# Scores of two graphs brought to all partitions by HBM instead of by products, new slots for the side steps, and one gather as fp32r products

## What was changed

Graphs 2 and 3 (FIRST_SPREAD = 2) have no pick products. GpSimd writes their whole scores into a third part of score_parts as well; one transpose turns the parts as before; ScalarE copies eight rows out (score_rows), SyncE stores them in HBM (8 KB) and loads them back broadcast to 128 partitions (score_bc, 1 MB for each graph), and VectorE multiplies by score_bc. All scores are evicted by ScalarE instead of VectorE. For graphs 1 to 3 VectorE makes the comparison of expert numbers that GpSimd made. The side steps have a table of slots each. The gate products and one half of the last graph's down sums move to the bank of the transposes, and the sums of the final check to a bank of the picks. Graph 1's gather is done with fp32r products: the map is copied as fp32r, z is split into a high part (ScalarE) and a low part (VectorE), and there are two products in place of each fp32 one.

```diff
-SCORE_PLACE = (7, 6, 6, 6)
-NORM_PLACE = (3, 2, 2, None)
-XT_PLACE = (6, 4, 4, None)
-XT_LOW_PLACE = (6, 5, 5, None)
+SLOTS = STEPS + DOWN_LAG
+NORM_AT = {2: ((1, 0),), 3: ((1, 1),), 11: ((2, 0), (2, 1)), 16: ((3, 0),), 17: ((3, 1),)}
+XT_AT = {5: 1, 13: 2, 19: 3}
+XT_LOW_AT = {5: 1, 13: 2, 19: 3}
+GATE_AT = {8: 1, 15: 2, 21: 3}
+TANH_AT = {9: 1, 16: 2, 22: 3}
+LOGITS_AT = {10: 1, 16: 2, 22: 3}
+DIFF_AT = {1: 0, 11: 1, 17: 2, 23: 3}
+SCORE_AT = {6: 0, 14: 1, 20: 2, 26: 3}
+FINISH_AT = {23: 0, 28: 1, 36: 2}
+CHECK_AT = 25
+FIRST_SPREAD = 2
+PICKED = FIRST_SPREAD * E
+ROW_AT = 64
-SQUARE_STEPS = (13, 14, 15, 16, 21, 22, 23, 24)
+SQUARE_STEPS = (12, 15, 18, 20, 21, 22, 23, 24)
...
+            def score_out(run, b):
+                k = b - FIRST_SPREAD
+                sp.wait_ge(score_rows_rdy, run * (B - FIRST_SPREAD) + k + 1)
+                sp.dma_start(score_hbm[b][:].rearrange("a (e n) -> (a e) n", e=E),
+                             score_rows[ROW_AT:ROW_AT + E, k, :]).then_inc(score_st[b], 16)
+                sp.wait_ge(score_st[b], 16 * (run + 1))
+                sp.dma_start(score_bc[:, k, :, :].rearrange("p e n -> p (e n)"),
+                             score_hbm[b][:].broadcast_to([P, E * N])).then_inc(score_bc_ld[b], 16)
...
-            pool.wait_ge(lidx_rdy, C * (nb + 1))
-            link(nc.gpsimd.tensor_copy(lidx_f[:, r, 0:2], lidx[:, r, 0:2]))
...
-            for k in range(2):
-                for t in range(C * b, C * b + C):
-                    link(nc.gpsimd.tensor_scalar(hit[:, k, t, :], expert_no[:], lidx_f[:, t, k:k + 1], prob[:, k, t:t + 1],
-                                                 ALU.is_equal, ALU.mult), k == 1 and t == C * b + C - 1)
...
+            pool.wait_ge(same_rdy, run * (B - 1) + b)
+            link(nc.gpsimd.tensor_tensor(pool_hit[:], pool_same[:, r, :, :],
+                                         pool_prob[:].rearrange("p t (k a) -> p t k a", a=1).broadcast_to([P, C, 2, E]), ALU.mult))
...
+            if b >= FIRST_SPREAD:
+                nc.gpsimd.tensor_copy(score_parts[:, r, ROW_PART, 0:E], score[:, r, :]).then_inc(score_rdy, 1)
...
+        def act_scores(act, run, b):
+            act.wait_ge(score_mm, run * B + b + 1)
+            if b >= FIRST_SPREAD:
+                nc.scalar.copy(score_rows[ROW_AT:ROW_AT + E, b - FIRST_SPREAD, :],
+                               bank[ROW_AT:ROW_AT + E, ROUTE, 0:N]).then_inc(score_rows_rdy, 1)
+            nc.scalar.copy(score_t[:, b, :], bank[:, ROUTE, 0:N]).then_inc(score_t_rdy, 1)
...
+            def z_high():
+                act.wait_ge(z_rdy, 2)
+                nc.scalar.copy(z1_hi[:], elu_exp[:, 1, :, :]).then_inc(z_hi_rdy, 1)
...
-                if PICK_LAG <= i < STEPS + PICK_LAG:
+                if PICK_LAG <= i < PICKED + PICK_LAG:
                     pe_pick(pe, run, i - PICK_LAG)
...
+                        if b == 0:
+                            mm = nc.tensor.matmul(dst, source0[:, j, part], elu_exp[:, b, j, :], start=(j == 0), stop=(j == C - 1))
+                        else:
+                            nc.tensor.matmul(dst, source1[:, j, part], z1_hi[:, j, :], start=(j == 0), stop=False)
+                            mm = nc.tensor.matmul(dst, source1[:, j, part], z1_lo[:, j, :], start=False, stop=(j == C - 1))
...
-        def dve_scores(dve, run, b):
-            dve.wait_ge(score_mm, run * B + b + 1)
-            nc.vector.tensor_copy(score_t[:, b, :], bank[:, ROUTE, 0:N]).then_inc(score_t_rdy, 1)
...
-            dve.wait_ge(pick_mm, n + 1)
+            if b < FIRST_SPREAD:
+                dve.wait_ge(pick_mm, run * PICKED + k + 1)
+            elif e == 0:
+                dve.wait_ge(score_bc_ld[b], 16 * (run + 1))
+            weight = bank[:, PICK[n % 2], 0:N] if b < FIRST_SPREAD else score_bc[:, b - FIRST_SPREAD, e, :]
...
-            nc.vector.tensor_tensor(hid[:, n % 2, :], act_out(n), bank[:, PICK[n % 2], 0:N],
-                                    ALU.mult).then_inc(hid_rdy, 1)
+            nc.vector.tensor_tensor(hid[:, n % 2, :], act_out(n), weight, ALU.mult).then_inc(hid_rdy, 1)
...
-            dve_experts(dve, 0, {0: [lambda: wdown_part(0)], 7: [lambda: wdown_part(1), lambda: gated(2)],
...
-                                 3 * E + 3: [check_peak_max], 3 * E + 5: [check_peaks_all], STEPS + 6: [check_flag]})
+            dve_experts(dve, 0, {0: [lambda: wdown_part(0)], 6: [lambda: wdown_part(1)], 7: [lambda: gated(2)],
...
+                                 CHECK_AT + 2: [check_peak_max], CHECK_AT + 4: [check_peaks_all], STEPS + 7: [check_flag]})
```

More of the change, by code:

```diff
@@ L112, in build @@
         onehot_t = sb("onehot_t", [P, FIRST_PICKED, C, N], BF16)
-        source = sb("source", [P, FIRST_PICKED, C, N])
+        source0, source1 = sb("source0", [P, C, N]), sb("source1", [P, C, N], F32R)
+        z1_hi, z1_lo = sb("z1_hi", [P, C, N], F32R), sb("z1_lo", [P, C, N], F32R)
         leader = sb("leader", [P, NT, 8], U32)
@@ L161, in build @@
         score_t = sb("score_t", [P, B, N], F32R)
+        score_rows = sb("score_rows", [P, B - FIRST_SPREAD, N])
+        score_bc = sb("score_bc", [P, B - FIRST_SPREAD, E, N])
+        score_hbm = {b: nc.dram_tensor(f"score_hbm{b}", [1, E * N], F32) for b in range(FIRST_SPREAD, B)}
         act_sb = sb("act_sb", [P, SILU_SLOTS, N])
@@ L197, in build @@
         XT, ROUTE, UP, PICK, DOWN = 0, 2, (4, 5), (1, 3), (6, 7)
+        CHECK = PICK[1]
         x_in = [sem(f"x_in{b}") for b in range(B)]
@@ L218, in build @@
         feat0_mm, neg0_rdy, exp0_rdy, h1_rdy = (sem(n) for n in ("feat0_mm", "neg0_rdy", "exp0_rdy", "h1_rdy"))
+        z_hi_rdy, z_lo_rdy = sem("z_hi_rdy"), sem("z_lo_rdy")
         feat1_mm, neg1_rdy, exp1_rdy, z_rdy, gather_mm, xa_rdy = (
@@ L233, in build @@
                              "score_step", "first_step", "score_rdy", "score_mm", "score_t_rdy"))
+        score_rows_rdy, lidx_f_rdy, same_rdy = sem("score_rows_rdy"), sem("lidx_f_rdy"), sem("same_rdy")
+        score_st, score_bc_ld = ({b: sem(f"{n}{b}") for b in range(FIRST_SPREAD, B)} for n in ("score_st", "score_bc_ld"))
         up_mm, pick_mm, silu_rdy, hid_rdy, hid_hi_rdy, hid_lo_rdy, down_mm, first_half_mm, out_rdy, stored = (
@@ L252, in build @@
         LOGIT_STEPS = 2 + C
-        SCORE_STEPS = 9
+        SCORE_STEPS = 5
+        ROW_PART = ROW_AT // 32
         FIRST_STEPS = 7
@@ L262, in act_out, with score_marks @@
             return act_sb[:, n % SILU_SLOTS, :]
+        def score_marks(run, b):
+            return 2 * (run * B + b + 1) + run * (B - FIRST_SPREAD) + max(0, b + 1 - FIRST_SPREAD)
         def down_sums(b, t):
-            return bank[:, UP[0], 0:D] if (b, t) == (B - 1, 1) else bank[:, DOWN[b % 2], t * D:(t + 1) * D]
+            return bank[:, XT, 0:D] if (b, t) == (B - 1, 1) else bank[:, DOWN[b % 2], t * D:(t + 1) * D]
         def turned_bank():
@@ L327, in _ @@
             sp.dma_start(a_sb[:], avec.rearrange("k h o -> h k o")).then_inc(check_ld, 16)
+            def score_out(run, b):
[6 more added lines that the diff above has]
+                             score_hbm[b][:].broadcast_to([P, E * N])).then_inc(score_bc_ld[b], 16)
+            score_out(0, 2)
+            score_out(0, 3)
             def store(run):
@@ L348, in general @@
                     sp.dma_start(ctxt_b, ctx_t[:, bass.ds(b * N, N)]).then_inc(g_graph_ld, 16)
+                for b in range(FIRST_SPREAD, B):
+                    score_out(1, b)
                 store(1)
@@ L469, in _ @@
             scores(pool, 0, 1)
-            row_power(pool, 0, 3)
             done = [0]
@@ L516, in check_lead @@
                 nc.gpsimd.tensor_scalar(good[:], lead[:], 0.0, None, ALU.is_gt).then_inc(good_rdy, 1)
+            row_power(pool, 0, 3)
             scores(pool, 0, 2)
+            scores(pool, 0, 3)
             check_rows()
-            scores(pool, 0, 3)
             check_bound()
@@ L535, in act_xt, with act_norm @@
             nc.scalar.copy(xt_hi[:, b, :, :], both(XT)).then_inc(xt_hi_rdy, 1)
-        def act_norm(act, run, b):
+        def act_norm(act, run, b, t):
             act.wait_ge(shift_rdy, run * B + b + 1)
-            for t in range(C):
-                nc.scalar.activation(xn[:, C * b + t, :], xa[:, C * b + t, :], ACT.Identity, bias=shift[:, C * b + t:C * b + t + 1],
-                                     scale=rstd[:, C * b + t:C * b + t + 1]).then_inc(xn2_rdy, 1)
+            nc.scalar.activation(xn[:, C * b + t, :], xa[:, C * b + t, :], ACT.Identity, bias=shift[:, C * b + t:C * b + t + 1],
+                                 scale=rstd[:, C * b + t:C * b + t + 1]).then_inc(xn2_rdy, 1)
         def act_gate(act, run, b):
@@ L568, in act_experts @@
             for i in range(STEPS + PICK_LAG):
-                b, e = i // E, i % E
                 if i < STEPS:
                     act_silu(act, run, i)
[L572 to L575, removed]
+                if i in TANH_AT:
+                    act_gate(act, run, TANH_AT[i])
+                if i in DIFF_AT:
```

(76 more changed lines are left out.)

30 lines of the change are left out of this document (13 added, 17 removed).

## The program it belongs to

```python
x = x + jnp.tanh(g_xattn[0]) * _L0_xattn_ref(ctx_512, _layernorm(x, axis=-1), ...)
x = x + jnp.tanh(g_ffn[0]) * _L0_ffn_ref(_layernorm(x, axis=-1), ...)

def gat_layer(x, adj, W, a_self, a_neigh, b):
    feat = jnp.einsum('nf,hfo->hno', x, W)
    ...
    e = e + MASK_VAL * (1.0 - adj)[None, :, :]
    alpha = jax.nn.softmax(e, axis=-1)
    out = jnp.einsum('hnm,hmo->hno', alpha, feat) + b[:, None, :]
    ...
    return jax.nn.elu(out)

def _L0_ffn_ref(x, Wg1, Wg2, Wup, bup, Wdown, bdown):
    ...
    logits = jnp.tanh(xt @ Wg1.T) @ Wg2.T
    _, top_idx = jax.lax.top_k(logits, K)            # K = 2 of E = 8
    top_scores = jax.nn.softmax(top_logits, axis=1)
    scores = jnp.zeros_like(logits).at[rows, top_idx].set(top_scores)
    up = jnp.einsum('td,ehd->teh', xt, Wup) + bup    # HE = 128 hidden, D = 256
    h = jax.nn.silu(up)
    down = jnp.einsum('teh,eoh->teo', h, Wdown) + bdown
    out = jnp.einsum('te,teo->to', scores, down)
```

## The kernel as it stood

| what | value |
|---|---|
| time, median of 3 runs | 91.03 us (90.33 to 91.17) |
| the profiled execution's own time | 89.88 us |
| its span | 88.0 us |
| PE busy | 79.7 us (91%), x587 |
| DVE busy | 66.2 us (75%), x214 |
| ACT busy | 52.3 us (59%), x125 |
| POOL busy | 42.2 us (48%), x95 |
| PE busy of 28 to 33 us | 3.67 of 5.00 us |
| PE busy of 44 to 73 us | all of 29.00 us |
| PE and DVE busy of 73 to 83 us | 9.72 and 8.20 of 10.00 us |

### Its profile

One profiled execution on the slowest core, in us unless ns is written; L12 is line 12 of the kernel. 1 busy time (PEld: TensorE's weight loads), 2 busy tenths in 40 slices (PEclk: granted clock), 3 DMA queues, 4 the chain that ended last, 5 costly groups with the idle time before them and its releaser, 6 DMA issues.

```text
span 88.0 us, 1904 instructions
## 1 busy us (share of the span) xinstructions
PE 79.7 (91%) x587; PEld 75.1 (85%) x587; DVE 66.2 (75%) x214; ACT 52.3 (59%) x125; POOL 42.2 (48%) x95
## 2 busy tenths in 40 slices
PE   4999999999998959999799999999999999999800
PEld 4988868978997939999699999999999999999600
DVE  4876998965799297999978599784368857898510
ACT  1429999765868642676975696878455545433100
POOL 7980858779766740429910019400876977000000
PEclk9999999999999999999999999999999999999999
DMA  1999728950380440000000000300000030003022
GB/s 35 271 277 385 320 19 335 417 194 7 119 252 26 119 117 2 0 0 11 4 0 0 0 7 0 123 0 0 0 7 0 16 103 0 0 0 119 4 81 64
DMA packets 4890, 7.56 MB, mean 86 GB/s; under 512 B 1258, under 2 KB 4044, under 8 KB 4492
## 3 DMA queue, kind: packets, MB, share of 16 engines
q1 hardware_dynamic: 4252, 5.54, 19.1%
q0 software_dynamic: 464, 1.59, 5.3%
q10 hardware_dynamic: 160, 0.26, 1.2%
HBM read 5.80 MB, written 1.59 MB: 84 GB/s over the span
## 4 chain that ended last, share of the span: by engine, by line
PE 59%; DVE 19%; issue 6%; ACT 5%; POOL 5%; DVEq 1%; POOLq 0%
PE bank L769 7%; PE bank L770 6%; PE bank L774 6%; PE bank L814 5%; PE bank L898 5%; PE bank L816 5%; PE bank L815 5%; DVE hid_lo L1118 5%; PE bank L919 4%; PE bank L925 3%; PE bank L789 3%; PE bank L887 2%; DVE h L1189 2%; POOL hit L383 2%; PE bank L722 2%
## 5 line engine op out<-in xcount | busy, mean ns | idle before, releaser
L556 ACT ACTIVATE act_sb<-bank,small_sb 128x256 f32<-128x256 f32 x32 | 14.9, 472 | 10.1 <-PE bank L774 9.6
L1110 DVE TENSOR_TENSOR hid<-act_sb,bank 128x256 f32<-128x256 f32 x32 | 13.4, 419 | 8.8 <-PE bank L789 7.3
L564 ACT CAST hid_hi<-hid 128x256 fp32r<-128x256 f32 x32 | 13.0, 407 | 10.9 <-DVE hid L1110 10.0
L814 PE MATMUL bank<-wdown_hi,hid_hi 128*128 128x256 f32 x64 | 18.4, 288 | 0.3 <-ACT hid_hi L564 0.3
L769 PE MATMUL bank<-xt_hi,wup_hi 128*128 128x256 f32 x64 | 17.8, 300 | 0.4 <-ACT act_sb L556 0.4
L816 PE MATMUL bank<-wdown_hi,hid_lo 128*128 128x256 f32 x64 | 18.1, 283 | 0.0
L815 PE MATMUL bank<-wdown_lo,hid_hi 128*128 128x256 f32 x64 | 18.0, 280 | 0.0
L770 PE MATMUL bank<-xt_hi,wup_lo 128*128 128x256 f32 x64 | 16.6, 281 | 0.0
L1118 DVE TENSOR_TENSOR hid_lo<-hid,hid_hi 128x256 fp32r<-128x256 f32 x32 | 13.4, 420 | 0.2
L774 PE MATMUL bank<-xt_lo,wup_hi 128*128 128x256 f32 x64 | 12.8, 281 | 0.0
L769 PEld LDWEIGHTS bank<-xt_hi,wup_hi 128*128 128x128 f32 x64 | 12.1, 188 | 0.7 <-ACT act_sb L556 0.6
(11 more groups left out here) (150 smaller groups left out, 170.1 us busy)
## 6 DMA issues: line engine op xcount, KB each, us to landing
x_sb<-in_x SPq DMA_DIRECT2D x4, 256.0 KB, 4.4
wup_sb<-in_wup SPq DMA_DIRECT2D x1, 1024.0 KB, 6.3
wdown_sb<-in_wdown SPq DMA_DIRECT2D x1, 1024.0 KB, 5.0
wdown_hi<-in_wdown POOLq DMA_DIRECT2D x1, 1024.0 KB, 6.1
out<-out_sb SPq DMA_DIRECT2D x3, 256.0 KB, 2.1
z_hbm<-elu_exp SPq DMA_DIRECT2D x2, 256.0 KB, 3.0
check_sb<-in_check_w SPq DMA_DIRECT2D x1, 320.0 KB
w_sb<-in_w SPq DMA_DIRECT2D x1, 256.0 KB, 4.7
```

What stands on the lines that cost most here:

```text
L556: nc.scalar.activation(act_out(n), bank[:, up_bank(n), 0:N], ACT.Silu, bias=bup_sb[:, k % E:k % E + 1]).then_inc(silu_rdy, 1)
L564: nc.scalar.copy(hid_hi[:, n % HID_SLOTS, :], hid[:, n % 2, :]).then_inc(hid_hi_rdy, 1)
L814: nc.tensor.matmul(dst, hid_hi[:, n % HID_SLOTS, part], wdown_hi[:, e, :], start=False, stop=False, skip_group_check=True)
L1110: nc.vector.tensor_tensor(hid[:, n % 2, :], act_out(n), bank[:, PICK[n % 2], 0:N], ALU.mult).then_inc(hid_rdy, 1)
```

## A guess before measuring

TensorE was taken as the limit from 44 us (1.55 us a slot), VectorE in the tail (0.89 us a step). 1.1 + 0.4 + 1.0 - 0.3 = 2.2 us off 91.03 gave 88.8 us, between 87.5 and 90.7.

## On the chip

The kernel now needs 4.4% less time.

The changed kernel took 87.77 us as the median of four executions (86.45 to 88.80), the kernel before 90.75 us with one more execution beside it (90.33 to 91.17). The ratio is 0.956, with a 95% interval of 0.945 to 0.967; it rests on the two shorter of the four executions, 86.45 and 87.13 us, as the other two, 88.40 and 88.80 us, lie more than 1.5% above the shortest, though the mean granted clock was alike in all four (0.986 to 0.991). The profiled execution took 87.13 us with a span of 85.3 us, against 89.88 and 88.0 us before. The kernel became faster by more than forecast: 3.0 us by the medians, about 4 us by the ratio, 2.7 us by the two profiles, where the forecast said 2.2 us.

What follows compares the result with a forecast made beforehand.

Steps and rivals of the forecast that it cites:

- the worth of the new slots ahead of step 17: Expert loop before step 17: two TensorE waits for scores shrink, 1.1 us for graph 0 and 0.4 us for graph 1.
- the trip by HBM: Scores of graphs 2 and 3: 7.4 us from transpose to use, losing 0.3 us at the tail's start, nothing in the middle.
- the picks: Sixteen picks of 0.12 us go: eight in slots 24 to 31 give 1.0 us, eight in the tail give nothing.
- The wait for graph 0's scores: TensorE's wait for score_t of graph 0: 1.1 us gone, as ScalarE evicts one slot earlier instead of VectorE.
- The scores of graph 1: TensorE's 0.5 us wait for GpSimd's parts: 0.4 us gone, as GpSimd's chain loses its cast and four comparisons.
- Picks and trip: Graphs 2 and 3: 1.0 us gained by picks in slots 24 to 31, 0.3 us lost at the tail's start.
- The tail at VectorE's pace: After the last up product: VectorE sets one step each 0.89 us, so removing eight picks there gains nothing.
- The gather counted as nothing: Graph 1's shorter gather: no gain, since TensorE only comes earlier to its wait for the first silu.
- The way to slower: Store and load 3 us longer delay silu and start the tail 3.3 us later: about 92.1 us; slower had chance 0.14.

## Afterwards

### Why the forecast had the direction and not the size

**The main cause.** The gain comes from the side steps that stand in the first eighteen slots of the expert loop, above all from one copy: the eviction of graph 0's transposed scores went from VectorE, where it stood behind two operations of 0.68 and 0.75 us, to ScalarE. That alone, put into the kernel before, gave 88.99 us against 91.02 us, and shortened the stage in which the first pick product waited from 3.19 to 1.83 us; the ratio, 0.983, makes it 1.5 us. With all side steps of slots 0 to 8 moved as in the change the kernel before took 88.82 us, and 1.93 us less from the first up products to the last. Undone in the changed kernel, the same side steps brought the first pick's wait of 1.3 us back. The full change took 2.54 us off the stages ahead of step 17, of 2.98 us in all between the two traces.

**The step that failed: the worth of the new slots ahead of step 17.** The forecast summed it as two waits of TensorE, 1.1 and 0.4 us, so 1.5 us; the stages, counted between the starts of the last up products of two steps, show 2.54 us, in the three parts that follow. A second step failed the other way: the trip by HBM, forecast to lose 0.3 us, lost 1.36 us in the trace of the changed kernel. These two misses, 1.04 and 1.06 us, cancel in that trace, so it is luck that the sum of 2.2 us came as near as it did to its 2.98 us; the 0.8 us left are the picks, worth 1.36 us instead of 1.0 us, and 0.44 us behind step 17 that other moved steps gave.

**The wait for graph 0's scores, forecast at 1.1 us: 1.46 us.** The figure was TensorE's idle time, which ends at modelled ends of matmuls. The queue of weight loads in the same trace of the kernel before shows the wait at its full length (total us, times, longest):

```profile
PEld bank L789 <- DVE score_t L1100: 1.3, 1, 1.3
PEld bank L729 <- POOL score_parts L394: 0.7, 1, 0.7
```

Measured by the stage from step 8 to step 9 it was 1.46 us (3.19 and 1.73 us), of which the eviction by ScalarE alone gave 1.36 us. Nor did one trace hold the whole price. Of the seven executions of before that ran beside the eviction's test, the two with a mean granted clock of 0.996 and 0.999 took 89.71 and 90.32 us, and the five at 0.966 to 0.981 took 90.97 to 92.25 us; with the eviction alone moved, four executions lay within 88.94 to 89.09 us. In the changed kernel with its first slots put back as before, the trace shows such a wait followed by three microseconds at 0.50 of the clock, in which 1.25 us were lost. The profiled execution of before had none of that, with 89.88 us where the median was 91.03 us. So it is likely that such stretches make up the rest between 2.0 us by the medians and 1.2 us by the trace from step 0 to step 31; but the fall itself was seen in one trace only, and of another kernel.

**Graph 0's slots ahead of that, forecast at nothing: 0.47 us.** The normalization of graph 1 stood as one piece of 1.08 us between two silus, and TensorE waited 0.57 us for the silu behind it (the weight loads' idle time in the trace of before). In two pieces in two slots, with the transposes a slot earlier, steps 0 to 8 took 6.90 us instead of 7.37 us; these moves were tried together, in the kernel before as in the changed one, so their shares are not shown. The forecast had no term for these steps.

**The scores of graph 1, forecast at 0.4 us: 0.61 us.** The whole wait went away; steps 9 to 17 took 12.81 us instead of 13.42 us. GpSimd's chain for these scores took about 2.5 us in the changed trace and 4.5 us before, as the forecast's mechanism has it. No run undid this part alone, so the cause is read from the two traces.

**Picks and trip, forecast at 1.0 - 0.3 = 0.7 us gained: nothing in the trace of the changed kernel.** With nobody waiting for the broadcast scores, steps 17 to 31 took 23.12 us, and with picks in place of the trip 23.93 us, so seven picks were worth 0.81 us there, and the tail took 10.08 instead of 10.63 us: together 1.36 us, where the forecast had 1.0 us. The trip took just that back. The forecast had 7.4 us from transpose to use; the trace had 8.6 and 8.8 us, as ScalarE took the rows over only after its hid_hi, and VectorE stood 0.88 us at graph 2 and 1.35 us at graph 3. Of that, 0.67 us showed in the middle, where the forecast had nothing, and 0.69 us in the tail, where it had 0.3 us. Multiplying by a ready tile took 86.04 us instead of 87.77 us; putting the picks back took 87.57 us. In another trace, that of the kernel with graph 1's gather in fp32 again, the store let the load go 0.94 us sooner and the trip cost 0.51 us. So this half of the change, the one with the most code, gave between nothing and 0.85 us by the traces, and the mistake there is in the other direction than that of the first slots.

**The tail at VectorE's pace: the pace right, the length not.** A step still takes 0.89 us, though eight pick products are gone from it. From step 31 to the last out_sb the tail took 10.89 us before and 10.77 us after, which hides two effects. Without picks VectorE enters the tail earlier: the hid of step 23 started 0.62 us after the last up products in the kernel before, where it waited for its pick product, and 0.99 us ahead of them in the changed kernel (start, us, engine, line, what, count, idle before and its releaser; the kernel before first):

```profile
72.88 0.42 DVE L1110 TENSOR_TENSOR hid<-act_sb,bank 128x256 f32<-128x256 f32 x1 [0.46 <-PE bank L789]
```

```profile
68.46 0.42 DVE L1169 TENSOR_TENSOR hid<-act_sb,score_bc 128x256 f32<-128x256 f32 x1
```

With picks put back into the changed kernel it was 0.61 us after them again. That is the 0.55 us above, which the forecast put at nothing, and the trip's wait of 0.69 us at graph 3 took it back. The 0.44 us gained behind step 17 came with picks in place too: 0.18 us in the middle and 0.26 us in the tail, where the short operations of the check flag went behind the last hid.

**The gather counted as nothing: right.** With graph 1's gather in fp32 again, silu began at 24.96 us instead of 24.99 us and all stages up to step 17 kept their lengths.

**The way to slower did not come.** It wanted store and load some 3 us longer than 6.9 us together; they took 7.2 us. Its price had a slip too: a tail that begins 3.3 us later gives 91.03 - 2.5 + 3.3 = 91.8 us, where the forecast added 3.6 us. The Trainium skill, "DMA: Bandwidth & Descriptors", section "Rules for kernel authors", says to issue a DMA early and wait on it late, so that its fixed part overlaps with compute. The trace bears that out from the losing side: four slots for graph 2 and six for graph 3 were 0.88 and 1.35 us too few.

### What to carry to other kernels

Where engines work in program order, look for the small copy that another engine waits for, and see what stands ahead of it in its queue: a copy of 0.4 us behind 1.4 us of work that was not urgent cost as much here (1.36 us by the stage) as the pick products of two graphs (0.81 us in the middle and 0.55 us in the tail). And look for every wait there, not only for those of the operations that the change is about. Size a wait of TensorE by the idle time of its weight loads or by the distance between equal instructions, not by ends that are modelled. A trip by HBM that replaces work must be given the measured way from its source to its first use, the queues ahead of both copies counted in; else it gives back what it saves, as it did here in the trace of the changed kernel.

### What the runs showed of the hardware

The granted clock of TensorE fell from 1.00 to 0.50, from 2.4 to 1.2 GHz, in one trace in the middle of the expert loop (the changed kernel with its first slots as before), shortly after TensorE had been busy for 0.91 us of two; it was back at 1.00 some three microseconds later. In the profiled execution of the kernel before, a wait of the same 1.3 us, with TensorE again busy for 0.91 us of two around it, left the clock at 1.00. The Trainium skill, "TensorE: Matmul & The Clock Gate", section "What's actually happening", tells of a clock gate set by how busy the array has been lately, with these two levels. The granted clocks of 1.00 and 0.50 here agree with both.

The mean granted clock of an execution counts its end too: 0.984 in one execution, with the eviction alone moved, came wholly from the stretch after 84 us, in which TensorE had no products left. It is no proof of a fall in the loop.

A store of 8 KB to HBM let the load behind it be issued after 1.27 to 1.39 us in six of eight cases, two in each of four traces of nearly the same program, and after 2.33 and 2.56 us in the two others. The load of 1 MB landed 4.7 to 6.0 us after its issue. A chain of the two varied by a microsecond from execution to execution.
